# Gated memory block with ternary feed-forward: 61 unread TensorE products in three waits around the first gate products

## Chip, cores and metric

One core of one Trainium2 chip. The metric is the device time of one execution in microseconds, the median of several runs. Engines are named TensorE (PE in the profile, its weight loads PEld), VectorE (DVE), ScalarE (ACT), GpSimd (POOL) and SyncE (SP).

## What is computed

```python
def _wkv(time_decay, time_first, k, v):
    w = -jnp.exp(time_decay)
    u = time_first
...
    def step(carry, kv_t):
        y_t = (e1 * aa + e2 * vt) / (e1 * bb + e2)
...
    gate = bit_linear(x, w_gate)
    up = bit_linear(x, w_up)
    activated = up * jnp.square(jax.nn.relu(gate))
    activated = subln(activated, subln_weight)
    return bit_linear(activated, w_down)
x = x + jnp.tanh(g_xattn[0]) * _L0_xattn_ref(8, 256, 512, L0_xattn_time_decay, L0_xattn_time_first, _layernorm(x, axis=-1), ctx_2048)
x = x + jnp.tanh(g_ffn[0]) * _L0_ffn_ref(_layernorm(x, axis=-1), L0_ffn_w_gate, L0_ffn_w_up, L0_ffn_w_down, L0_ffn_subln_weight)
```

x is 8 x 256 x 512, the feed-forward width 2048, all float32. `bit_linear` rounds the activations of a row to 8-bit whole numbers by their largest magnitude, and a weight matrix to -1, 0 and 1 by the mean of its magnitudes, and multiplies the two.

## The kernel before

The work goes by batch element (`Batch(n)`, 8 of them), each with two halves s of 128 tokens. For each batch: the decay recurrence runs as a scan on VectorE over time, after TensorE has turned the exponentials (`turn_exp`, L366) to channels by time; ScalarE and GpSimd divide; TensorE turns the result back (`turn_y`, L375); VectorE adds it to x (`residual`, L884, output x in the profile); ScalarE, GpSimd and VectorE do the second layernorm (`ln2_...`; GpSimd's step on z is L1273) and its rounding; TensorE turns the rounded rows (`turn_xq`, L392), ScalarE copies them out (L610) as `xq_t`. Then come the gate and up products (`gate_up(b, s, j)`, L405 and L413, four chunks j of 512 columns, four products of 128 x 128 by 512 each), ScalarE's relu (L638) and square (L642), VectorE's product with the up bank (`act_chunk`, L923, output stage_b), GpSimd's product with the norm weights (`act_g_chunk`, L1312) and quantization (`quant`, L1348), TensorE's `turn_q` (L431) and `down` (L445), and the output.

In the first 60 us the three weight matrices are made ternary beside this. Their magnitudes are summed by ScalarE (L658) and VectorE (`weight_abs`, L1006); TensorE adds the sums over partitions (`weight_total(w)`, L475, in columns 4w to 4w+3 of `ps_out`); VectorE makes three small steps of it (`weight_scale(w)`, L1012 to L1018, each of which raises `w_scale` by one); then the matrices are rounded (L664, L1032, L1354) and cut to -1, 0, 1 (L670, L1025, L1362). `gate_up` on the first half waits for the ternary chunk that it reads.

Every engine's order is written out by hand, and every engine runs its own list strictly in that order, with semaphores between them. The place of the change is the head of TensorE's list, L481 to L498. Gate and up banks are three in rotation: gate of g in `ps_gu[2 * g % 3]`, up in `ps_gu[(2 * g + 1) % 3]`, so that the first four groups use banks 0, 1, 2 and 0. `ps_gu[2]` is thus first written by the second gate group. `ps_out` is used by the three totals, and from batch 1 on by `down`. `ident16` is a 16-bit identity matrix which GpSimd makes once at the start (`ident16_set`).

The functions that the change touches and what they call:

Of the kernel before, what the change touches and what calls it, by code (L numbers as in the profile page):

```python
# [28 lines left out]
P = 128  # L29
# [21 lines left out]
def build(nc, x, ctx_v, small, w_gate_t, w_up_t, w_down_t, subln, ident_in, out):  # L51
# [9 lines left out]
    with ExitStack() as stack:  # L61
        def sb(name, shape, dt=F32):
            return stack.enter_context(nc.sbuf_tensor(name, shape, dt))

        def psum(name):
            return stack.enter_context(nc.psum_tensor(name, [P, 512], F32))

        def sem(name):
            return stack.enter_context(nc.semaphore(name))
# [32 lines left out]
        ident16 = sb("ident16", [P, P], F16)  # L102
# [49 lines left out]
        ps_gu = [psum(f"ps_gu{i}") for i in range(3)]  # L152
# [7 lines left out]
        ps_out = psum("ps_out")  # L160
# [7 lines left out]
        ident16_set = sem("ident16_set")  # L168
# [10 lines left out]
        w_scale = sem("w_scale")  # L179
# [71 lines left out]
        def gate_bank(g):  # L251
            return ps_gu[2 * g % 3]

        def up_bank(g):
            return ps_gu[(2 * g + 1) % 3]
# [99 lines left out]
        def _(pe):  # L355
            def turn_exp(b, half):

                if half == 0:
                    pe.wait_ge(exp_done, SL * b.n + SL)
                if not (b.n == 0 and half == 0):  # L360
                    pe.wait_ge(terms_done, KT * b.n + 2 * half)
                for k in range(2):
                    for s in range(SL):
                        at = k * T + s * P
                        c = (2 * half + k) * P
                        last = pe.transpose(ps_exp[:, at:at + P], e_tok[:, s, c:c + P], ident[:, :])  # L366
                last.then_inc(exp_turned, 1)

            def turn_y(b, s):

                pe.wait_ge(y_done, b.n + 1)
                if not (b.n == 0 and s == 0):
                    pe.wait_ge(x2_done, SL * b.n + s)
                for k in range(KT):
                    last = pe.transpose(ps_y[:, k * P:(k + 1) * P], numer[:, k, s * P:(s + 1) * P], ident[:, :])  # L375
                last.then_inc(y_turned, 1)

            def turn_xq(b, s):

                pe.wait_ge(z_rounded, SL * b.n + s + 1)  # L380
                if b.n == 0 and s == 0:
                    pe.wait_ge(ident16_set, 1)
                if s == 0 and b.n > 1:
                    pe.wait_ge(q_t_ready[1], SL * b.n - 2)
                elif s == 0 and b.n == 1:
                    pe.wait_ge(xq_t_ready, 2)
                elif s == 1 and b.n > 0:
                    pe.wait_ge(q_t_ready[1], SL * b.n - 1)
                elif s == 1:
                    pe.wait_ge(xq_t_ready, 1)  # L390
                for k in range(KT):
                    last = pe.transpose(ps_xq[:, k, :], z_low[:, s, k * P:(k + 1) * P], ident16[:, :])  # L392
                last.then_inc(xq_turned, 1)

            def gate_up(b, s, j):
                g = NCH * (SL * b.n + s) + j
                new_weights, fresh = b.n == 0 and s == 0, b.n == 0 and s == 0 and j < 2
                if new_weights:
                    pe.wait_ge(w_ternary[0][j], 1)
                if j == 0:  # L400
                    pe.wait_ge(xq_t_ready, SL * b.n + s + 1)
                if g > 1:
                    pe.wait_ge(act_done, g - 1)
                for k in range(KT):
                    last = pe.matmul(gate_bank(g)[:, :], xq_t[:, b.parity, k, s * P:(s + 1) * P],  # L405
                                     wg[:, k, j * CH:(j + 1) * CH], start=(k == 0), stop=(k == KT - 1))
                last.then_inc(gate_ready, 1)
                if new_weights:
                    pe.wait_ge(w_ternary[1][j], 1)
                if g > 0:  # L410
                    pe.wait_ge(relu_done, g)
                for k in range(KT):
                    last = pe.matmul(up_bank(g)[:, :], xq_t[:, b.parity, k, s * P:(s + 1) * P],  # L413
                                     wu[:, k, j * CH:(j + 1) * CH], start=(k == 0), stop=(k == KT - 1))
                last.then_inc(up_ready, 1)
# [54 lines left out]
            def weight_total(w):  # L470

                if w > 0:
                    pe.wait_ge(w_scale, 3 * w)
                pe.wait_ge(w_abs_done[w], 4)
                pe.matmul(ps_out[:, 4 * w:4 * w + 4], ones[:, :], w_abs[:, w, :], start=True, stop=True)\  # L475
                    .then_inc(w_total, 1)

            pe.wait_ge(consts_set, 3)
            pe.wait_ge(ident_landed, 16)

# [5 lines left out]
            turn_y(Batch(0), 1)  # L486
            weight_total(1)
            turn_exp(Batch(1), 1)
            turn_xq(Batch(0), 0)
            gate_up(Batch(0), 0, 0)  # L490
            gate_up(Batch(0), 0, 1)
            weight_total(2)
            turn_y(Batch(1), 0)
            turn_xq(Batch(0), 1)
# [1002 lines left out]
```

## Time and profile before

| what | us |
|---|---|
| median of 3 runs | 262.27 |
| lowest and highest run | 262.17, 262.4 |
| the profiled execution, its own time | 262.24 |
| span of the profiled execution | 260.4 |
| TensorE, VectorE, ScalarE, GpSimd busy | 210.1, 226.6, 234.3, 209.3 |
| mean granted TensorE clock | 0.993 |

The span runs from the first to the last instruction; the 1.8 us between it and the execution's own time lie around it. A matmul's duration in the trace contains its way through the array, so that two in a row overlap: four 512-wide products of 379 ns each make a group of 1.04 us. A row of the timeline is a group of equal instructions: its start, the time from its start to its last end, and in brackets the idle time of the engine ahead of it with what ended it.

### The profile page before, as it was taken

What the parts mean: (1) busy time and instruction counts of PE and PEld (TensorE: products, weight loads), DVE (VectorE), ACT (ScalarE), POOL (GpSimd) and SP (SyncE); (2) the same over time, 40 slices, a digit from 0 to 9 for tenths busy, and PEclk for the clock granted to TensorE, in tenths of its full rate; (3) what the DMA queues carried; (4) which work ended last, traced back from release to release, by engine and by line L of the source; (5) the groups of instructions that cost most, each with busy time, mean ns of one, the idle gap of its engine ahead of it and who ended that gap; (6) DMA issues with size and microseconds to landing.
All of it is one profiled execution on the core that took longest, in us unless ns stands there. A gap on an engine that the chain in (4) does not pass through costs nothing.

```text
span 260.4 us, 4104 instructions
## 1 busy us (share of the span) xinstructions
PE 210.1 (81%) x1238; PEld 112.2 (43%) x1238; DVE 226.6 (87%) x376; ACT 234.3 (90%) x378; POOL 209.3 (80%) x281
## 2 busy tenths in 40 slices
PE   0112326596599989998999899989998999999985
PEld 0111212242245544554455445544654445444544
DVE  5888989999999999999999999999988866595681
ACT  5589999999999999999999999999999989798930
POOL 1305999989999988998899889989987899989720
PEclk9999999979999999999999999999999999999999
DMA  6999999240003012301140204010101010100112
GB/s 226 393 387 377 387 387 399 87 165 26 0 0 89 35 44 78 105 20 63 60 122 0 87 37 122 3 40 0 43 0 42 0 44 1 40 3 0 40 43 81
DMA packets 15637, 26.54 MB, mean 102 GB/s; under 512 B 896, under 2 KB 5376, under 8 KB 15488
## 3 DMA queue, kind: packets, MB, share of 16 engines
q1 hardware_dynamic: 15328, 26.22, 28.5%
q8 instruction: 10, 0.16, 0.3%
q10 hardware_dynamic: 288, 0.07, 0.1%
q14 instruction: 11, 0.09, 0.1%
HBM read 22.09 MB, written 4.19 MB: 101 GB/s over the span
## 4 chain that ended last, share of the span: by engine, by line
PE 64%; POOL 17%; DMA 5%; issue 4%; SPq 3%; DVE 3%; ACT 2%; POOLq 0%; DVEq 0%
PE ps_out L445 18%; PE ps_gu L405 18%; PE ps_gu L413 17%; PE ps_turn_q L431 5%; DMA v_in<-ctx_v 5%; POOL stage_b L1312 4%; POOL wu L1362 3%; SPq L288 3%; PE ps_y L375 2%; POOL ratio L1294 2%; PE ps_wkv L366 2%; POOL stage_b L1354 2%; POOL wg L1362 1%; ACT xq_t L610 1%; PE ps_turn_q L392 1%
## 5 line engine op out<-in xcount | busy, mean ns | idle before, releaser
L1312 POOL TENSOR_TENSOR stage_b<-stage_b,subln_b 128x512 f32<-128x512 f32 x63 | 80.1, 1290 | 0.6
L405 PE MATMUL ps_gu<-wg,xq_t 128*128 128x512 bf16 x256 | 67.4, 387 | 5.6 <-DVE stage_b L923 4.2
L413 PE MATMUL ps_gu<-wu,xq_t 128*128 128x512 bf16 x256 | 67.2, 386 | 1.3 <-POOL wu L1362 1.1
L445 PE MATMUL ps_out<-wd,stage_q 128*128 128x512 f16 x240 | 54.3, 379 | 0.4 <-DVE out_sb L1001 0.4
L923 DVE TENSOR_TENSOR stage_b<-ps_gu,relu_sq 128x512 f32<-128x512 f32 x64 | 43.6, 683 | 9.7 <-ACT relu_sq L642 7.5
L638 ACT ACTIVATE relu_sq<-ps_gu 128x512 f32<-128x512 f32 x64 | 37.8, 593 | 3.7 <-PE ps_gu L405 3.6
L642 ACT ACTIVATE relu_sq<-relu_sq 128x512 f32<-128x512 f32 x63 | 39.3, 628 | 0.6
L413 PEld LDWEIGHTS ps_gu<-wu,xq_t 128*128 128x128 bf16 x256 | 25.3, 100 | 33.2 <-issue 2.2
L928 DVE TENSOR_REDUCE am<-stage_b 128x1 f32<-128x2048 f32 x15 | 34.1, 2274 | 3.4 <-POOL stage_b L1312 3.4
L864 DVE TENSOR_TENSOR_SCAN hist<-decay_row,ps_wkv 128x1024 f32<-128x1024 f32 x16 | 36.5, 2279 | 0.2
L620 ACT ACTIVATE stage_q<-ps_turn_q 128x1024 f16<-128x1024 f16 x31 | 31.7, 1021 | 5.4 <-PE ps_turn_q L431 4.5
L405 PEld LDWEIGHTS ps_gu<-wg,xq_t 128*128 128x128 bf16 x256 | 23.1, 99 | 28.6 <-DVE stage_b L923 4.8
L445 PEld LDWEIGHTS ps_out<-wd,stage_q 128*128 128x128 f16 x240 | 23.2, 98 | 28.2 <-DVE out_sb L1001 0.6
L1348 POOL TENSOR_SCALAR stage_q<-stage_b,s 128x2048 f16<-128x2048 f32 x15 | 29.6, 1972 | 2.9 <-DVE s L992 1.7
L646 ACT ACTIVATE trash<-stage_b 128x2048 bf16<-128x2048 f32 x15 | 28.7, 1911 | 0.8 <-DVE stage_b L923 0.8
L366 PE MATMUL ps_wkv<-ident,e_tok 128*128 128x128 f32 x64 | 11.6, 312 | 15.1 <-ACT e_tok L583 10.4
L431 PE MATMUL ps_turn_q<-ident,stage_q 128*128 128x128 f16 x248 | 18.9, 219 | 5.8 <-ACT xq_t L610 3.9
L875 DVE SCALAR_TENSOR_TENSOR ratio<-ps_wkv,bonus,hist 128x512 f32<-128x512 f32 x32 | 22.5, 744 | 0.1
L431 PEld LDWEIGHTS ps_turn_q<-ident,stage_q 128*128 128x128 f16 x248 | 15.8, 98 | 12.0 <-issue 5.9
L1294 POOL TENSOR_TENSOR ratio<-ratio 128x1024 f32<-128x1024 f32 x8 | 18.9, 2363 | 1.0 <-ACT ratio L630 1.0
L366 PEld LDWEIGHTS ps_wkv<-ident,e_tok 128*128 128x128 f32 x64 | 9.1, 163 | 17.9 <-issue 9.6
L1001 DVE SCALAR_TENSOR_TENSOR out_sb<-ps_out,osc,x 128x512 f32<-128x512 f32 x15 | 11.2, 750 | 4.3 <-PE ps_out L445 3.4
(111 smaller groups left out, 345.3 us busy)
## 6 DMA issues: line engine op xcount, KB each, us to landing
x_in<-x SPq DMA_DIRECT2D x8, 512.0 KB, 3.7
v_in<-ctx_v SPq DMA_DIRECT2D x8, 512.0 KB, 4.5
stage_a<-w_gate_t SPq DMA_DIRECT2D x4, 1024.0 KB, 11.9
stage_b<-w_up_t SPq DMA_DIRECT2D x4, 1024.0 KB, 14.1
out<-out_sb SPq DMA_DIRECT2D x15, 256.0 KB, 2.1
stage_q<-w_down_t SPq DMA_DIRECT2D x2, 1024.0 KB, 14.4
stage_a<-w_down_t SPq DMA_DIRECT2D x2, 1024.0 KB, 9.0
subln_b<-subln SPq DMA_DIRECT2D x1, 1024.0 KB, 12.4
```

Source lines behind the costliest of these rows:

```text
L405: last = pe.matmul(gate_bank(g)[:, :], xq_t[:, b.parity, k, s * P:(s + 1) * P], wg[:, k, j * CH:(j + 1) * CH], start=(k == 0), stop=(k == ...
L413: last = pe.matmul(up_bank(g)[:, :], xq_t[:, b.parity, k, s * P:(s + 1) * P], wu[:, k, j * CH:(j + 1) * CH], start=(k == 0), stop=(k == KT ...
L431: last = pe.transpose(ps_q[:, i, :], q16[:, s, m * P:(m + 1) * P], ident16[:, :])
L445: last = pe.matmul(ps_out[:, :], q_t[:, s, m, :], wd[:, m, :], start=(m == 0), stop=(m == IT - 1))
L620: sc.activation(q_t[:, s, h * IT // 2:(h + 1) * IT // 2, :], ps_q[:, :, :], ACT.Copy, bias=-ROUND16)\
L638: sc.activation(relu_sq[:, j % 2, :], gate_bank(g)[:, :], ACT.Relu).then_inc(relu_done, 1)
L642: sc.activation(relu_sq[:, j % 2, :], relu_sq[:, j % 2, :], ACT.Square).then_inc(square_done[j], 1)
L864: ve.tensor_tensor_scan(hist[:, half, 1:], decay_row[:, half, :, :, :].rearrange("p i k t -> p (i k t)"), ps_wkv[:, :, :].rearrange("p i c ...
L923: ve.tensor_tensor(act[:, s, j * CH:(j + 1) * CH], up_bank(g)[:, :], relu_sq[:, j % 2, :], ALU.mult).then_inc(act_done, 1)
L928: ve.tensor_reduce(am3[:, s:s + 1], act_g[:, s, :], AX_X, ALU.max, apply_absolute_value=True)\
L1312: pool.tensor_tensor(act_g[:, s, c], act[:, s, c], subln_b[:, c], ALU.mult).then_inc(act_g_done, 1)
L1348: pool.tensor_scalar(q16[:, s, :], act_g[:, s, :], s2[:, s:s + 1], ROUND16, ALU.mult, ALU.add)\
```

## The change

A helper issues a number of products of the 16-bit identity with itself into the first 128 columns of a bank. Nothing reads what they write: the second gate group starts bank `ps_gu[2]` afresh, and `ps_out` is written afresh by the total after them, in its own columns, and later by `down`. It is called at three places of TensorE's list: 27 products before `turn_xq(Batch(0), 0)`, 10 behind it, and 24 between the second gate and up group and `weight_total(2)`, there behind an added wait for the sixth step of `w_scale`.

```diff
@@ -475,6 +475,12 @@
                 pe.matmul(ps_out[:, 4 * w:4 * w + 4], ones[:, :], w_abs[:, w, :], start=True, stop=True)\
                     .then_inc(w_total, 1)
 
+            def keep_busy(bank, count):
+
+                pe.wait_ge(ident16_set, 1)
+                for _ in range(count):
+                    pe.matmul(bank[:, 0:P], ident16[:, :], ident16[:, :], start=True, stop=True)
+
             pe.wait_ge(consts_set, 3)
             pe.wait_ge(ident_landed, 16)
 
@@ -486,9 +492,13 @@
             turn_y(Batch(0), 1)
             weight_total(1)
             turn_exp(Batch(1), 1)
+            keep_busy(ps_gu[2], 27)
             turn_xq(Batch(0), 0)
+            keep_busy(ps_gu[2], 10)
             gate_up(Batch(0), 0, 0)
             gate_up(Batch(0), 0, 1)
+            pe.wait_ge(w_scale, 6)
+            keep_busy(ps_out, 24)
             weight_total(2)
             turn_y(Batch(1), 0)
             turn_xq(Batch(0), 1)
```

TensorE's order in this place before, from the last transposes of batch 1's exponentials (L366) to the third gate group (operands by the program's names, output first):

```order
L366 MATMUL ps_wkv<-ident,e_tok 128x128 x4
L392 MATMUL ps_turn_q<-ident,z 128x128 x4
L405 MATMUL ps_gu<-wg,xq_t 128x512 x4
L413 MATMUL ps_gu<-wu,xq_t 128x512 x4
L405 MATMUL ps_gu<-wg,xq_t 128x512 x4
L413 MATMUL ps_gu<-wu,xq_t 128x512 x4
L475 MATMUL ps_out<-w_abs,ones 128x4
L375 MATMUL ps_y<-ident,ratio 128x128 x4
L392 MATMUL ps_turn_q<-ident,z 128x128 x4
L405 MATMUL ps_gu<-wg,xq_t 128x512 x4
```

The same place with the change:

```order
L366 MATMUL ps_wkv<-ident,e_tok 128x128 x4
L482 MATMUL ps_gu<-ident 128x128 x27
L392 MATMUL ps_turn_q<-ident,z 128x128 x4
L482 MATMUL ps_gu<-ident 128x128 x10
L405 MATMUL ps_gu<-wg,xq_t 128x512 x4
L413 MATMUL ps_gu<-wu,xq_t 128x512 x4
L405 MATMUL ps_gu<-wg,xq_t 128x512 x4
L413 MATMUL ps_gu<-wu,xq_t 128x512 x4
L482 MATMUL ps_out<-ident 128x128 x24
L475 MATMUL ps_out<-w_abs,ones 128x4
L375 MATMUL ps_y<-ident,ratio 128x128 x4
```

The three rows of L482 are new; every other instruction of TensorE keeps its place among the rest, and the lists of the other engines are the same.

## Rows read from the trace of the kernel before

**Rows 1.** The page: TensorE to GpSimd busy, and the chain that ended last.
```profile
PE 210.1 (81%) x1238; PEld 112.2 (43%) x1238; DVE 226.6 (87%) x376; ACT 234.3 (90%) x378; POOL 209.3 (80%) x281
PE 64%; POOL 17%; DMA 5%; issue 4%; SPq 3%; DVE 3%; ACT 2%; POOLq 0%; DVEq 0%
```

**Rows 2.** The chain in order of time: start, us, what.
```profile
43.21 3.75 POOL wu L1362 x2
...
81.37 0.66 PE ps_y L375 x4
```

**Rows 3.** The timeline of TensorE: start, us, instruction, idle before and releaser.
```profile
35.28 0.56 PE L475 MATMUL ps_out<-w_abs,ones 128*128 128x4 f32 x2 [4.46 <-DVE w_abs L1006]
35.70 1.09 PE L366 MATMUL ps_wkv<-ident,e_tok 128*128 128x128 f32 x4
39.75 0.61 PE L392 MATMUL ps_turn_q<-ident,z 128*128 128x128 f16 x4 [2.95 <-ACT z L603]
41.73 1.87 PE L405 MATMUL ps_gu<-wg,xq_t 128*128 128x512 bf16 x4 [1.37 <-ACT xq_t L610]
43.39 1.65 PE L413 MATMUL ps_gu<-wu,xq_t 128*128 128x512 bf16 x4
...
47.02 1.04 PE L413 MATMUL ps_gu<-wu,xq_t 128*128 128x512 bf16 x4 [1.12 <-POOL wu L1362]
49.58 0.36 PE L475 MATMUL ps_out<-w_abs,ones 128*128 128x4 f32 x2 [1.52 <-DVE w_abs L1006]
...
51.30 1.75 PE L405 MATMUL ps_gu<-wg,xq_t 128*128 128x512 bf16 x4 [0.54 <-DVE stage_b L923]
52.84 1.91 PE L413 MATMUL ps_gu<-wu,xq_t 128*128 128x512 bf16 x4
...
63.04 1.04 PE L405 MATMUL ps_gu<-wg,xq_t 128*128 128x512 bf16 x4 [2.04 <-DVE stage_b L923]
...
70.97 0.62 PE L431 MATMUL ps_turn_q<-ident,stage_q 128*128 128x128 f16 x8 [1.81 <-POOL stage_q L1348]
```

**Rows 4.** Stretches: length, TensorE busy (instructions), granted clock, DMA share, GB/s.
```profile
51.50:54.80 3.30, 3.30 (x10) 0.50 0.79 274
61.00:63.00 2.00, 0.00 (x0) 1.00 0.00 0
70.90:80.90 10.00, 9.91 (x58) 1.00 0.00 0
```

**Rows 5.** The timeline of ScalarE, 45 to 54 us.
```profile
45.59 1.06 ACT L638 ACTIVATE relu_sq<-ps_gu 128x512 f32<-128x512 f32 x2
...
52.46 0.58 ACT L610 ACTIVATE xq_t<-ps_turn_q 128x512 bf16<-128x512 f16 x1
53.09 0.60 ACT L638 ACTIVATE relu_sq<-ps_gu 128x512 f32<-128x512 f32 x1
```

**Rows 6.** The timeline of VectorE, 49 to 59 us.
```profile
49.97 0.16 DVE L1012 TENSOR_REDUCE w_tot<-ps_out 128x1 f32<-128x4 f32 x1 [0.42 <-PE ps_out L475]
...
51.07 0.74 DVE L884 SCALAR_TENSOR_TENSOR x<-ps_y,tanh_g,x_in 128x512 f32<-128x512 f32 x1
...
55.03 0.67 DVE L923 TENSOR_TENSOR stage_b<-ps_gu,relu_sq 128x512 f32<-128x512 f32 x1
...
58.35 0.69 DVE L923 TENSOR_TENSOR stage_b<-ps_gu,relu_sq 128x512 f32<-128x512 f32 x1 [0.19 <-ACT relu_sq L642]
```

**Rows 7.** GpSimd's waits from 49 to 82 us: total, times, longest; all rows.
```profile
POOL z L1273 <- DVE x L884: 0.5, 1, 0.5
POOL kap L1286 <- POOL kap_cube L1282: 0.2, 1, 0.2
```

**Rows 8.** L405 to 72 us (ns min/median/max), and the page's groups of L431.
```profile
L405 PE MATMUL ps_gu<-wg,xq_t x35: 379/379/634, 41.7 to 71.9; 128*128 128x512 bf16 x35
...
L431 PE MATMUL ps_turn_q<-ident,stage_q 128*128 128x128 f16 x248 | 18.9, 219 | 5.8 <-ACT xq_t L610 3.9
...
L431 PEld LDWEIGHTS ps_turn_q<-ident,stage_q 128*128 128x128 f16 x248 | 15.8, 98 | 12.0 <-issue 5.9
```

## The prediction

> **What bounds the kernel now.** I read the page first [rows 1]. No engine is alone at the top: TensorE is busy for 81% of the span, VectorE for 87%, ScalarE for 90%, GpSimd for 80%. The chain that ended last gives TensorE 64% and GpSimd 17%, so the two share the path and the question is which of them holds it where the change acts, between 36 and 60 us. The chain in order of time has the answer in two halves: nearly unbroken GpSimd work from 43 to 81 us, then TensorE work to the end; one early piece and the turning point are shown [rows 2].
>
> Next the timeline of TensorE [rows 3]. Up to 60 us it is a queue full of holes, and the holes are the three waits in which the change puts its products: after the transposes that start at 35.70 and take 1.09 us (end 36.79) until 39.75; after those that start at 39.75 (end 40.36) until 41.73; after the second up product, which starts at 47.02 (end 48.06), until 49.58. The last is released by VectorE's weight sum.
>
> Then the granted clock by stretches [rows 4]. It is 0.50, the 1.2 GHz level, from 51.5 to 54.8 us, and 1.00, the 2.4 GHz level, in the other stretches shown. The clock column says nothing of the start of the kernel; there durations speak: four 512-wide products take 1.87 us at 41.73 and 1.91 us at 52.84, against 1.04 us at 47.02. So the engine ran slow up to some point inside the group that begins at 43.39, fast after it, slow once more within the group at 51.30, and fast from about 54.9 on. The two slow stretches with real products in them are what the change can shorten: about 41.7 to 44.6 and 51.5 to 54.9, 2.9 and 3.4 us. At the fast level their work would take half, which is a gain **on TensorE's own queue** of 1.45 + 1.7 = 3.15 us.
>
> **Whether anyone waits for those products.** In the first stretch, nobody. The second up product could not start before 47.02, since GpSimd made its ternary weights until then (1.12 us idle, released by L1362) [rows 3]; ScalarE reads both gate banks at 45.59 in its own order, with no idle time before it [rows 5]. A faster first stretch makes the hole before 47.02 longer.
>
> In the second stretch there is one reader that starts close behind. The last of the four gate products starts one slow pitch (0.43 us, below) before the up products at 52.84 and lasts 0.634 us [rows 8], so it ends at 53.05, and ScalarE's relu starts at 53.09; the operation before it ends at 52.46 + 0.58 = 53.04 [rows 5]. ScalarE's neighbours overlap by about 0.1 us (two relus take 1.06 us at 45.59, one 0.58 to 0.60), so the relu could start at 52.94: 0.15 us are to be had. VectorE's product at 55.03 shows no idle time before it, so the up product (end 54.75) doesn't hold it; the one at 58.35 waited 0.19 us for ScalarE and would inherit the 0.15 us [rows 6].
>
> Now GpSimd [rows 7]. Its last wait for another engine is the 0.5 us before 51.94, for VectorE's x (L884). From there to 82 us the waits view lists one more, 0.2 us on its own result. It works through its own queue until TensorE, at 70.97, waits 1.81 us for its quantized activations (L1348) [rows 3]. From 70.9 to 80.9 TensorE is busy for 9.91 of 10.00 us [rows 4]. What TensorE, ScalarE or VectorE win after 51.94 is therefore lost at the latest at 70.97. And the x at 51.07 goes back, without a hole in VectorE but 0.42 us for TensorE's answer, to the weight sum that ended at about 49.5: TensorE's total at 49.58, VectorE's three small steps from 49.97, one activation product, then x [rows 6]. That stretch ran at full clock already (49.58 lies before the fall). **The point from which the whole tail hangs is 49.58, and the change cannot make it earlier.**
>
> **The change, term by term.** The 61 products are 128 wide, 16-bit, each with its weight load.
>
> 1. The 27. The clock is low there. Price of one: a quarter of the pitch of a slow 512-wide product. At 52.84 four take 1.91 us and one alone 0.634 us, the longest of its kind [rows 3, 8]: (1.91 - 0.634) / 3 = 0.425 us, and a quarter of that is 0.106 us. So 27 x 0.106 = 2.87 us, from at most 36.79 to 39.66. The transposes start at 39.75. Cost 0, cover 0.1 us; and ScalarE's order gives some more behind it, since the gate products waited for its eviction until 41.73, not for the transposes that ended at 40.36.
> 2. The 10. 10 x 0.106 = 1.06 us, from 40.36 to 41.42, before 41.73. Cost 0.
> 3. The first gate and up products at the fast level: gain 1.45 us on TensorE, 0 on the path, because of 47.02.
> 4. The added wait for the sixth scale step holds nothing: the sixth step is the scale of the up weights, without which GpSimd could not have been writing their ternary form at 43.21 [rows 2]. Behind it in the queue stand the 24 products, the total, the transposes of y.
> 5. The 24. At full clock eight transposes of the same form take 0.62 us, one 0.219 us: (0.62 - 0.219) / 7 = 0.057 us each [rows 3, 8]. 24 x 0.057 = 1.38 us, from 48.06 to at most 49.44, against 49.58. Cost 0, with 0.14 us of cover. At the low level they take 24 x 0.106 = 2.54 us, to 50.60, and the cover is gone. Between the two I take the fast value, since the products at 47.02 ran fast.
> 6. The fall at about 51.5 avoided: 1.7 us on TensorE, 0.15 us on ScalarE, 0 at the end. The bounds are 0 and 1.7 us; I take 0, being nearest to the 1.81 us wait at 70.97 and GpSimd's closed row of work.
>
> Sum: 0 against the profiled execution's own 262.24 us, 0.03 us below the median of the runs shown. Forecast **262.2 us**, with its own range 261.9 to 262.5, which are the 0.15 us of item 6 and the spread of the runs shown (262.17 to 262.4), doubled.
>
> **Rivals.** A measurement of this kernel can tell 0.2% (0.5 us) from no change.
>
> *Slower: the 24 run at the low level.* The change speeds up the first gates, and so opens a hole. Three groups of four stand between 41.73 and the hole. A fast group takes 1.04 us with its last product's end (at 47.02), and 0.22 us a product without it ((1.04 - 0.379) / 3), so the three take 12 x 0.22 + 0.16 = 2.8 us and end at about 44.5. TensorE is then idle until 47.02, for 2.5 us. The longest holes that the clock survived are shorter: 2.0 us before 63.04 and 1.8 us before 70.97 [rows 3, 4]. It fell after 47.9 to 51.3, in which the engine did two small products for the total and eight transposes. If the clock falls around the new hole, the 24 last until 50.60 and the total's pair takes 0.56 us (as at 35.28) instead of 0.36: VectorE's w_tot goes from 49.97 to 51.1, the x, GpSimd and all the rest by 1.1 us. 263.3 us; 264.2 if the up product before them is slow too (0.86 us more). It decides once the 24 cost over 1.5 us. Against it: four full-width products stand on either side of the hole, and the 24 are inside the time that follows. Chance 0.17. On the fall after 47.9: the Trainium skill (TensorE: Matmul & The Clock Gate, "Part 4: PE-mode transpose") says that transposes don't count as busy time of the engine in the same way. By that rule the eight transposes did not help the clock there, and real products on both sides of the new hole would; without it this rival is likelier.
>
> *Faster: the slow products lie on the path.* If ScalarE's earlier relu is worth more than I see, for instance because GpSimd and VectorE collide less when VectorE's work shifts (GpSimd's L1312 is on the chain throughout), up to the 1.7 us of item 6 come through: 260.5 us. Against it are the 2.0 us hole before 63.04, in which TensorE gives back any lead, and the closed row of GpSimd. Chance 0.14.
>
> *Slower: the weight loads show.* Each of the 24 has its own load of 0.098 us [rows 8]. If a load is not hidden behind the product before it, the pitch is 0.098 us instead of 0.057: 24 x 0.098 = 2.35 us, to 50.41, and the path moves by 0.83 us, to 263.1 us. The eight transposes, with loads of the same length, kept 0.057 us, which speaks against it. Chance 0.03. A rule that leans this way: the Trainium skill (TensorE: Matmul & The Clock Gate, "Back-to-back issue gap") gives about 81 ns each for sustained pairs of weight load and 128-wide product; by it the 24 take 1.94 us, end at 50.0 and cost 0.4 us.
>
> *The change doesn't do what it says.* The clock falls all the same, somewhere after the 24, with only a total, transposes and a wait ahead of it. Items 3 and 6 are worth nothing to the end in either case, so 262.2 us too. Chance 0.06.
>
> **How the numbers follow.** The forecast has 0.60. Its own chance and the 0.06 of the change that does nothing make 0.66 for no change; 0.17 + 0.03 is 0.20 for slower; faster has 0.14. The predicted time is the forecast's. The range takes in the forecast's 261.9 to 262.5 and reaches up to the slower rival, 263.3; left out are the faster case (0.14) and the 24 slow behind a slow up product.
>
> **What would show each step.** Right: groups of 27, 10 and 24 in the timeline; the transposes still at about 39.7; the first gate products in 1.04 us from about 41.7; an idle TensorE from about 44.5 to 47.0; the total at about 49.6; no stretch at 0.50 between 51 and 55 us; GpSimd's z (L1273) at about 51.9; TensorE waiting longer before 63.0 and as before at about 71. Wrong: the total at 50.6 or later with the 24 in over 2 us (the slower rival), or GpSimd's z at its old place and TensorE's wait for L1348 ending earlier than 70.9 (the faster one).

## The result, and the profile after

The changed kernel takes 263.09 us, the median of 22 executions, against 262.14 us for 22 of the kernel before: a ratio of 1.0028 with a 95% interval of 1.0018 to 1.0038 (the two medians alone give 1.0036). It is slower: the interval lies wholly above 1, and its centre above the 0.2% that the prediction named as the limit.

The median hides a split that matters for the cause. The kernel before lies between 261.74 and 262.40 us. Of the changed kernel's 22 executions, 9 lie at 262.03 to 262.55 and 13 at 262.98 to 263.51. So one program has two times, about 1.1 us apart. The profiled execution (263.28 us, span 261.5) is of the longer group. Below, "long" means over 262.9 us.

Beside each execution's time stands its mean granted clock. It leaves out the start of the kernel, where the products ran slow while the clock column said 1.00. A mean of 0.999 or 1.000 goes with no low stretch in the traces, 0.993 with one (the kernel before, the changed kernel), 0.987 with two (e7 below), 0.980 with three times as much (e1). The kernel before had no fall in 15, about one in 36 and about two in 36 of the 87 executions for which this mean is listed, so the trace of [rows 4] shows one of its courses. Of the changed kernel's executions the four without a fall took 262.03 to 262.55 us, and all 13 long ones had at least one.

TensorE's timeline in it, to be read against [rows 3]. Lines behind the change are ten higher than before in the other engines' code (L884 is L894 now, L1273 is L1283, L1348 is L1358); the new products are L482.

```profile
36.48 3.09 PE L482 MATMUL ps_gu<-ident 128*128 128x128 f16 x27
39.65 0.40 PE L392 MATMUL ps_turn_q<-ident,z 128*128 128x128 f16 x4
39.88 0.72 PE L482 MATMUL ps_gu<-ident 128*128 128x128 f16 x10
41.63 1.02 PE L405 MATMUL ps_gu<-wg,xq_t 128*128 128x512 bf16 x4 [1.03 <-ACT xq_t L620]
...
46.93 1.89 PE L413 MATMUL ps_gu<-wu,xq_t 128*128 128x512 bf16 x4 [2.55 <-POOL wu L1372]
48.61 2.13 PE L482 MATMUL ps_out<-ident 128*128 128x128 f16 x24
50.58 0.34 PE L475 MATMUL ps_out<-w_abs,ones 128*128 128x4 f32 x2
...
71.98 0.62 PE L431 MATMUL ps_turn_q<-ident,stage_q 128*128 128x128 f16 x8 [1.98 <-POOL stage_q L1358]
```

The 27 fit in their wait, the transposes are not late, the first gate group is fast (1.02 us, before 1.87). Then TensorE is idle for 2.55 us where it was idle for 1.12. The second up group, fast before, takes 1.89 us, the 24 begin about 0.8 us later for it and last 2.13 us, and the total stands at 50.58 instead of 49.58. The clock in the hole, in the stretch that holds the up group and most of the 24, and behind it (columns: length; busy and instructions of TensorE, its loads, VectorE, ScalarE, GpSimd; granted clock; DMA share; GB/s):

```profile
44.50:46.80 2.30, 0.00 (x0) 0.00 (x0) 2.30 (x3) 2.30 (x6) 2.30 (x2) 0.94 0.71 272
46.60:49.80 3.20, 2.87 (x16) 1.76 (x17) 2.85 (x4) 3.20 (x5) 3.13 (x4) 0.50 0.05 12
50.00:53.30 3.30, 2.65 (x28) 1.96 (x27) 2.27 (x7) 1.97 (x2) 1.69 (x2) 1.00 0.81 251
```

The clock falls at the end of the hole, to the 1.2 GHz level, and the place where it was low before, 51.5 to 54.8 [rows 4], is high now. VectorE and GpSimd then show who waits, against [rows 6, 7]:

```profile
50.96 0.16 DVE L1022 TENSOR_REDUCE w_tot<-ps_out 128x1 f32<-128x4 f32 x1 [1.51 <-PE ps_out L475]
...
52.06 0.74 DVE L894 SCALAR_TENSOR_TENSOR x<-ps_y,tanh_g,x_in 128x512 f32<-128x512 f32 x1
```

```profile
POOL z L1283 <- DVE x L894: 1.6, 1, 1.6
POOL kap L1296 <- POOL kap_cube L1292: 0.2, 1, 0.2
```

VectorE's wait for the total grows from 0.42 to 1.51 us, x goes from 51.07 to 52.06, GpSimd's wait for x from 0.5 to 1.6 us, and TensorE gets its quantized activations at 71.98 instead of 70.97. The 1.0 us is unchanged from 49.6 to 72. The chain of waits now runs through the new products themselves:

```profile
46.93 1.89 PE ps_gu L413 x4
48.82 1.93 PE ps_out L482 x24
50.74 0.19 PE ps_out L475 x2
...
50.96 0.17 DVE w_tot L1022
```

### The profile page after: what moved, and what is told of

It reads as the page before. It is cut to its first block, busy times and chain, and to the rows that moved or that the text cites. A ratio compares the mean times of both kernels' runs of the same rounds, so it can differ in the third digit from the quotient of the medians.

```text
span 261.5 us, 4227 instructions
## 1 busy us (share of the span) xinstructions
PE 213.0 (81%) x1299; PEld 116.9 (45%) x1299; DVE 226.5 (87%) x376; ACT 234.4 (90%) x378; POOL 210.2 (80%) x281
## 4 chain that ended last, share of the span: by engine, by line
PE 66%; POOL 13%; ACT 6%; issue 5%; DMA 4%; DVE 4%; SPq 1%; POOLq 0%; DVEq 0%; ACTq 0%
PE ps_out L445 18%; PE ps_gu L413 18%; PE ps_gu L405 18%; PE ps_turn_q L431 5%; DMA stage_a<-w_gate_t 4%; POOL wu L1372 2%; POOL stage_b L1322 2%; PE ps_y L375 2%; POOL ratio L1304 2%; ACT wg L668 2%; POOL stage_a L1364 2%; POOL stage_b L1364 2%; PE ps_wkv L366 2%; POOL wg L1372 1%; ACT xq_t L620 1%
## 5 line engine op out<-in xcount | busy, mean ns | idle before, releaser
L1322 POOL TENSOR_TENSOR stage_b<-stage_b,subln_b 128x512 f32<-128x512 f32 x63 | 81.2, 1307 | 0.6
L405 PE MATMUL ps_gu<-wg,xq_t 128*128 128x512 bf16 x256 | 65.8, 379 | 6.2 <-DVE stage_b L933 5.2
L405 PEld LDWEIGHTS ps_gu<-wg,xq_t 128*128 128x128 bf16 x256 | 22.8, 98 | 28.8 <-DVE stage_b L933 5.4
L1358 POOL TENSOR_SCALAR stage_q<-stage_b,s 128x2048 f16<-128x2048 f32 x15 | 29.6, 1976 | 2.9 <-DVE s L1002 1.6
L431 PE MATMUL ps_turn_q<-ident,stage_q 128*128 128x128 f16 x248 | 18.9, 219 | 6.0 <-ACT xq_t L620 3.9
L366 PE MATMUL ps_wkv<-ident,e_tok 128*128 128x128 f32 x64 | 11.6, 312 | 14.9 <-ACT e_tok L593 10.3
L431 PEld LDWEIGHTS ps_turn_q<-ident,stage_q 128*128 128x128 f16 x248 | 15.8, 98 | 12.2 <-issue 5.9
L366 PEld LDWEIGHTS ps_wkv<-ident,e_tok 128*128 128x128 f32 x64 | 9.1, 163 | 17.7 <-issue 9.4
```

The lines of the kernel that those rows point to most:

```text
L431: last = pe.transpose(ps_q[:, i, :], q16[:, s, m * P:(m + 1) * P], ident16[:, :])
L1322: pool.tensor_tensor(act_g[:, s, c], act[:, s, c], subln_b[:, c], ALU.mult).then_inc(act_g_done, 1)
L1358: pool.tensor_scalar(q16[:, s, :], act_g[:, s, :], s2[:, s:s + 1], ROUND16, ALU.mult, ALU.add)\
```

## Experiments

**First theory (A):** the 24, when the clock is low for them, delay the weight total, and that is the whole loss; the fall in itself costs nothing. Rivals: B, the low clock itself costs (slow up group, total and transposes of y); C, the fillers ahead of the first gate cost.

**e1_no24: without the 24**

```diff
             gate_up(Batch(0), 0, 1)
-            pe.wait_ge(w_scale, 6)
-            keep_busy(ps_out, 24)
             weight_total(2)
```

> The 27 and the 10 stay, the 24 and their added wait are gone. Theory A (the 24, run at the low clock level, are what costs; the fall itself costs next to nothing): the clock still falls in some executions around the hole before the second up product, which then takes 1.9 instead of 1.0 us, but ends by 48.8 and the total stays at 49.5 to 49.6; 262.1 to 262.4 us, no execution above 262.7. Rival B (what costs is the clock itself being low for the second up product, the total and the transposes of y): as the changed kernel, about 263.1 us. Rival C (the fillers ahead of the first gate cost, through the transposes or the eviction): also 263 us, with the first gate later than 41.8.

Measured: 262.32 us (262.10 to 262.61, 11 executions), ratio 1.0004 (0.9995 to 1.0013), none of them long. The profiled one happens to show the fall in the same hole:

```profile
46.81 1.89 PE L413 MATMUL ps_gu<-wu,xq_t 128*128 128x512 bf16 x4 [2.56 <-POOL wu L1370]
49.35 0.56 PE L475 MATMUL ps_out<-w_abs,ones 128*128 128x4 f32 x2 [0.65 <-DVE w_abs L1014]
49.77 1.09 PE L375 MATMUL ps_y<-ident,ratio 128*128 128x128 f32 x4
...
51.28 1.87 PE L405 MATMUL ps_gu<-wg,xq_t 128*128 128x512 bf16 x4
```

```profile
46.90:53.50 6.60, 5.95 (x20) 2.86 (x21) 5.91 (x12) 5.99 (x8) 5.82 (x5) 0.50 0.44 147
64.00:67.20 3.20, 3.16 (x12) 1.77 (x12) 3.20 (x3) 3.14 (x8) 2.84 (x5) 0.50 0.00 0
```

Here the up group, the total's pair, the transposes of y and the third gate group are all at the low level, the clock falls a second time at about 64, and the execution takes 262.30 us. The other ten have mean granted clocks of 0.980 to 0.993, so the clock fell in every one of the eleven, and none is long. B and C are out: the low clock between 46.9 and 53.5 costs at most some tenths, and so do the 27 and the 10.

**e2_only24: without the 27 and the 10**

```diff
-            keep_busy(ps_gu[2], 27)
             turn_xq(Batch(0), 0)
-            keep_busy(ps_gu[2], 10)
             gate_up(Batch(0), 0, 0)
```

> The 27 and the 10 are gone, the 24 stay. Theory A: the first gates run slow as before, the hole before the second up product is 1.1 us again, the clock stays high through it and the 24 run in 1.4 us, done before 49.5; the total at 49.6; 262.1 us in nearly every execution, and no stretch at the low level at 51 to 55 us, without any gain. If the 24 cost in themselves, at any clock: 262.6 us or more, with the total later than 49.7.

Measured: 262.21 us (261.90 to 263.32, 12 executions), ratio 1.0005 (0.9997 to 1.0014). Eleven as expected; one, the profiled one, is long, which A did not foresee. Its first part is what A says: the hole is short, the 24 fast, the total in time.

```profile
46.93 1.04 PE L413 MATMUL ps_gu<-wu,xq_t 128*128 128x512 bf16 x4 [1.15 <-POOL wu L1370]
47.81 1.50 PE L482 MATMUL ps_out<-ident 128*128 128x128 f16 x24
49.47 0.36 PE L475 MATMUL ps_out<-w_abs,ones 128*128 128x4 f32 x2 [0.16 <-DVE w_abs L1014]
51.19 1.02 PE L405 MATMUL ps_gu<-wg,xq_t 128*128 128x512 bf16 x4 [0.54 <-DVE stage_b L931]
...
70.88 0.62 PE L431 MATMUL ps_turn_q<-ident,stage_q 128*128 128x128 f16 x8 [1.99 <-POOL stage_q L1356]
71.34 1.45 PE L405 MATMUL ps_gu<-wg,xq_t 128*128 128x512 bf16 x4
72.58 1.91 PE L413 MATMUL ps_gu<-wu,xq_t 128*128 128x512 bf16 x4
...
76.91 3.62 PE L445 MATMUL ps_out<-wd,stage_q 128*128 128x512 f16 x16
```

```profile
69.00:70.80 1.80, 0.00 (x0) 0.00 (x0) 1.80 (x3) 1.80 (x2) 1.80 (x1) 1.00 0.00 0
71.90:75.10 3.20, 3.20 (x15) 1.57 (x13) 3.17 (x4) 2.94 (x3) 3.20 (x4) 0.50 0.00 0
```

The reader is to see a second place. The hole before 71 is 1.99 us here and was 1.81 [rows 3]; the clock falls behind it, and now TensorE has no more holes to hide the slow products in. The first down products start at 76.91, 1.4 us later than in the kernel before:

```profile
75.51 3.61 PE L445 MATMUL ps_out<-wd,stage_q 128*128 128x512 f16 x16
```

The second group of them starts at 91.43 instead of 90.36, and this 1.1 us stays to the end. The hole is wider because the third gate group was fast (1.02 us at 51.19, before 1.75): ScalarE and VectorE run some 0.15 us ahead, the last gate and up groups before the hole with them, and GpSimd, which ends the hole, does not. That the clock fell because of these 0.18 us is not shown: the profiled executions of e4 and e10 below have the same hole of 1.99 us, and the clock stayed high behind it.

**e3_twelve: 12 instead of 24**

```diff
-            keep_busy(ps_out, 24)
+            keep_busy(ps_out, 12)
```

> 24 products become 12. Theory A: even at the low level 12 take 1.3 us, so they end by 49.9 at the latest and usually about 0.2 us after the weight sum (up product slow, streaming ends 48.6, 12 x 0.107 to 49.9): loss at most 0.3 us, 262.1 to 262.5 us, no execution near 263.3. Rival B: 263.1 us as with 24.

Measured: 262.52 us (261.96 to 263.51, 12 executions), ratio 1.0013 (1.0001 to 1.0024). Better than with 24, but three executions are at 263.27, 263.37 and 263.51, which A excluded, and three more at 262.58 to 262.79. All six had a fall (mean clock 0.987 or 0.993); which of them come from the 12 at the low level and which from the second place is not shown. The profiled one has the clock high throughout and takes 261.96 us.

**e4_hole and e10_hole_again: the opened hole filled too**

```diff
-            def gate_up(b, s, j):
+            def gate_up(b, s, j, between=0):
...
                 last.then_inc(gate_ready, 1)
+                if between:
+                    pe.wait_ge(w_scale, 6)
+                    keep_busy(ps_out, between)
...
-            gate_up(Batch(0), 0, 1)
-            pe.wait_ge(w_scale, 6)
+            gate_up(Batch(0), 0, 1, between=42)
             keep_busy(ps_out, 24)
```

> 42 more of the products between the second gate group and the second up group, in the hole that the change opened (1 x 42 x 0.057 = 2.4 us of 2.55 us). Theory A: the clock stays high through the hole in nearly every execution, the 24 take 1.4 us and are done before the weight sum, the total is at 49.5 to 49.6, and the time is that of the kernel before, 262.1 us, with one narrow group of executions. The whole first and second slow stretch is then gone from TensorE, 3.15 us of its time: if any of that lay on the path, the time is below 261.7. If it isn't the hole that lets the clock fall, the executions split as in the changed kernel, and the median is about 263.

Measured: 262.25 us (261.85 to 263.56, 12 executions), ratio 1.0012 (0.9999 to 1.0025). Eight are where the kernel before is, one is at 262.83 and three are at 263.41 to 263.56. The profiled one (262.15 us) has the clock high from its first rise to the end:

```profile
44.16 2.51 PE L485 MATMUL ps_out<-ident 128*128 128x128 f16 x42
46.84 1.04 PE L416 MATMUL ps_gu<-wu,xq_t 128*128 128x512 bf16 x4 [0.18 <-POOL wu L1374]
47.72 1.50 PE L485 MATMUL ps_out<-ident 128*128 128x128 f16 x24
49.39 0.36 PE L478 MATMUL ps_out<-w_abs,ones 128*128 128x4 f32 x2 [0.17 <-DVE w_abs L1018]
```

So the 3.15 us that TensorE can save in the two slow stretches bring nothing at the end that can be measured. A was too small a theory for the rest.

**Second theory (A2):** two places cost, the 24 behind the hole before the second up group, and TensorE's dense work behind the hole before 71. The second run of the same kernel was made for their number.

> The kernel with the hole before the second up group filled and the hole before 71 left open, once more, for the number of its slow executions: by A2 some one in four at 263.3 to 263.5, from the fall at about 71 us alone; if the earlier three in twelve were chance, none.

Measured: 262.19 us (261.69 to 263.44, 12 executions), ratio 1.0005 (0.9993 to 1.0018), two long ones, at 263.42 and 263.44. In both runs together 5 of 24 are long.

**e5_hole_71: the hole before 71 filled as well**

```diff
+            pe.wait_ge(w_scale, 9)
+            keep_busy(ps_out, 22)
             turn_q(Batch(0), 0, 0)
```

> The filled hole of the run before (42 more products ahead of the second up group), and 22 more of the products ahead of the first turn of quantized activations, in TensorE's wait of 2.0 us before 71 us. Theory A2 (there are two places where the clock can fall with a cost: the hole before the second up group, whose price is the 24 at half speed, and the hole before 71, which the change widened from 1.8 to 2.0 us by making TensorE and ScalarE early, and whose price is TensorE's dense work after it at half speed): both are filled, so no execution above 262.8, median 262.1 to 262.2. Rival: the executions at 263.4 of the filled hole come from the 24 after all, in some positions of the clock; then they stay, one in four.

Measured: 262.22 us (262.14 to 262.42, 11 executions), ratio 1.0005 (0.9996 to 1.0013), none long. In the profiled one the clock falls at about 63 for a while, and the time is 262.20 us.

**e6_all_holes: the remaining holes too**

```diff
+            pe.wait_ge(w_scale, 9)
+            keep_busy(ps_out, 20)
             gate_up(Batch(0), 1, 2)
...
+            keep_busy(ps_out, 10)
             gate_up(Batch(0), 1, 3)
```

> As the run before it, with 20 more products in the hole before 63 us and 10 in the one before 67, so that no hole of TensorE over 1.2 us is left between 36 and 72 us. A2: the clock is never low after its first rise; narrow group at 261.9 to 262.2, about 0.1 us better than the kernel before at most, since nothing of TensorE's work between 42 and 71 is waited for. If the time falls below 261.6, slow products in this stretch did lie on the path in part of the executions.

Measured: 262.10 us (261.61 to 262.24, 11 executions), ratio 0.9998 (0.9989 to 1.0006). The clock never falls in the profiled execution, the mean clock of the others is 0.999 or 1.000 too, and nothing is gained that can be told from no change.

**e7_change_71: the changed kernel with only the hole before 71 filled**

```diff
             gate_up(Batch(0), 1, 3)
+            pe.wait_ge(w_scale, 9)
+            keep_busy(ps_out, 22)
             turn_q(Batch(0), 0, 0)
```

> The changed kernel with the 22 products in the hole before 71 alone; the hole before the second up group stays. A2: the share of slow executions falls but stays near one half, all of them with the 24 at half speed: two groups, 262.1 and 263.2 us, median anywhere between. If the hole before 71 is no cause, the share stays at 14 in 22; if it is the only one, no slow execution is left.

Measured: 263.27 us (262.04 to 263.61, 12 executions), ratio 1.0033 (1.0018 to 1.0048); 8 of 12 are long, where I expected a smaller share than the changed kernel's 13 of 22. The hole before the second up group is thus enough for the loss. That the hole before 71 has a part in the changed kernel's loss is not shown by this run. In the profiled execution (263.45 us) all 24 are at the low level:

```profile
46.95 1.32 PE L413 MATMUL ps_gu<-wu,xq_t 128*128 128x512 bf16 x4 [2.54 <-POOL wu L1374]
48.06 2.77 PE L482 MATMUL ps_out<-ident 128*128 128x128 f16 x24
50.62 0.52 PE L475 MATMUL ps_out<-w_abs,ones 128*128 128x4 f32 x2
```

**e9_48: the late total at the high clock**

e5_hole_71 with 48 products in place of the 24:

```diff
-            keep_busy(ps_out, 24)
+            keep_busy(ps_out, 48)
```

> Both costly holes filled, and 48 products instead of 24 ahead of the total. The clock is high for them in every execution: 48 x 0.057 = 2.75 us, from 47.8 to 50.6, 1.1 us beyond the weight sum. If the tail hangs on the total alone and at any clock, every execution is 1.0 to 1.1 us longer than with 24: 263.2 to 263.3 us in one narrow group. If the loss of the changed kernel came from the low clock as such, and not from the late total, the time stays at 262.2.

Measured: 263.21 us (263.12 to 263.26, 4 executions), ratio 1.0039 (1.0024 to 1.0053): one narrow group, 0.99 us above e5.

```profile
47.82 2.84 PE L485 MATMUL ps_out<-ident 128*128 128x128 f16 x48
50.50 0.34 PE L478 MATMUL ps_out<-w_abs,ones 128*128 128x4 f32 x2
```

This is the cleanest proof, though of four executions only: the clock is high in the profiled one (1.00 from 36 to 100 us), the total is at 50.50 as in the changed kernel's 50.58, and the time is that of its long group. The two executions with a mean clock of 0.999 and 1.000 took 263.15 and 263.12 us. In all other versions and the kernel before, 61 executions have such a mean, and none took over 262.55 us. So long executions were seen without a fall only where the 48 made the total late. What costs at this first place is when the total comes, whatever delays it.

**e8_swap_all: x first on VectorE**

All holes filled as in e6, and:

```diff
-            act_chunk(Batch(0), 0, 0)
             residual(Batch(1), 0)
+            act_chunk(Batch(0), 0, 0)
```

> All holes filled, and on VectorE the residual of batch 1 (x, L884) ahead of the first activation product instead of behind it. If the tail hangs on x through GpSimd's z, as the prediction read it, then z starts as soon as GpSimd is free, 0.4 to 0.5 us earlier than before, and the time falls by as much: 261.6 to 261.8 us. The activation product goes 0.65 us later and with it the third gate group; at the high clock level that group still ends before ScalarE's relu. If another chain is close behind, 262.0 or more.

Measured: 262.02 us (261.53 to 262.14, 11 executions), ratio 0.9997 (0.9988 to 1.0005). The expected gain did not come. GpSimd's z starts 0.55 us earlier than before, at 51.39 instead of 51.94, and the lead holds for a long way: GpSimd's next wait, for ScalarE's sum of squares, ends at 54.30, and the step behind it stood at 54.92 before; its last product with the norm weights ahead of the quantization starts at 66.86 instead of 67.58.

```profile
51.39 0.69 POOL L1290 TENSOR_SCALAR z<-x,sum 128x512 f32<-128x512 f32 x1
...
54.30 0.19 POOL L1277 TENSOR_SCALAR ve<-ssq 128x1 f32<-128x1 f32 x1 [0.97 <-ACT trash L614]
...
68.76 1.98 POOL L1365 TENSOR_SCALAR stage_q<-stage_b,s 128x2048 f16<-128x2048 f32 x1 [0.62 <-DVE s L1009]
```

Then it waits 0.62 us for VectorE's scale, and its quantization starts at 68.76, only 0.18 us earlier than the 68.94 of the kernel before. Before, that scale (L992) started at 68.03 and was done at 68.24, 0.70 us ahead of the quantization, so it did not stand close behind. In this version it is itself late and starts at 68.45. The first line is of the kernel before, the second of this one:

```profile
52.34 1.36 DVE L1032 TENSOR_SCALAR stage_a<-stage_a,w_inv 128x2048 f32<-128x2048 f32 x1
...
52.31 2.10 DVE L1049 TENSOR_SCALAR stage_a<-stage_a,w_inv 128x2048 f32<-128x2048 f32 x1
```

VectorE's rounding step took 2.10 instead of 1.36 us, while GpSimd's product beside it took 1.27 instead of 2.24. What GpSimd won by the swap, VectorE lost, and the two meet at the quantization. Why the two steps changed their durations no run shows. The experiment therefore does not say what an earlier x alone would bring. None of these versions is faster than the kernel before by more than its interval.

## Why the prediction was wrong

Item by item, as the prediction numbered them.

Items 1 and 2 held. The 27 took 3.09 us with their tail, (3.09 - 0.314) / 26 = 0.107 us each (0.314 us is the longest product of this form at the low level), and the transposes stood at 39.65. Item 4 held: behind the added wait the 24 followed the up group at once. Item 3 held in both halves: TensorE won its time, nobody waited for it, and the hole behind it was 2.55 us against the 2.5 us worked out.

**Item 5 is the step that failed.** It took the fast price for the 24 "since the products at 47.02 ran fast". They ran fast in the kernel before, with a hole of 1.12 us ahead of them; item 3 of the same change made that hole 2.55 us. The duration was read from a row whose condition the change removes. The two prices themselves were right: 24 took 1.50 us at the high level, (1.50 - 0.219) / 23 = 0.056 us each, and 2.77 us at the low one, 0.107 us each. So was the place: 1.52 us of cover. The rival had the mechanism with its price (263.3 us; the long group lies at 262.98 to 263.51) but a chance of 0.17. In the runs 13 of 22 executions were long. The two that were traced, one of the changed kernel and one of e7, went that way; for the others it is argued from their times and from e1, e4 and e5. The reason given against it, real products on either side of the hole, did not protect the clock.

The rival's price was for all 24 and the total's pair at the low level. In the execution with the trace the clock came back during the 24, but the up group ahead of them was slow too, and the two differences nearly cancel: 1.0 instead of 1.1 us. (The rival's own terms, 1.02 us for the total's start and 0.20 for its pair, add up to 1.2; in e7, where all 24 are slow, the pair ends 1.2 us later than before.)

**Item 6** was right in its sum but left out a consequence. The 0.15 us on ScalarE are there, and no gain reaches the end (e4, e6). But "lost at the latest at 70.97" took a lead for harmless. The lead widens the hole before 71 from 1.81 to 1.99 us, and e2's trace shows the clock falling behind it, in TensorE's dense work. Of the versions with that hole widened and the 24 fast or kept short, e2, e3, e4 and e10, 9 of 48 executions are long; of those with it filled as well, e5, e6 and e8, 0 of 33. That e2's profiled execution lost its time there is shown; that the other eight did is argued from these counts, as it is that the wider hole makes the fall likelier. In the kernel before one of 109 executions was long, at 263.31 us; its trace is not there to say why.

That everything hangs on the total's 49.58 was right for delays (e9). For gains it stays open, since e8 made x early and VectorE's scale late at once.

The rival of visible weight loads is out: the pitch is 0.056 us in e2 and e4, not the 0.098 us of a load, nor the 81 ns of the Trainium skill (TensorE: Matmul & The Clock Gate, "Back-to-back issue gap"). The faster rival is out by e6. What the Trainium skill (TensorE: Matmul & The Clock Gate, "Part 4: PE-mode transpose") says of transposes, that they don't count as busy time in the same way, is left open here: with 24 ordinary products put ahead of the same eight transposes the clock held to 54.8 (e2), but they also filled the wait of 1.52 us there, and no run replaced the transposes themselves. What the prediction drew from it for the new hole did not hold: ordinary products stood on both sides, and the clock fell behind 2.55 us.

The median of 263.09 us lay inside the stated range, which had been stretched for this rival; the direction was wrong, and that it lay inside is owed to the stretch and not to the forecast's working.

## What to carry to other kernels

Before you price an instruction by a row of the old trace, ask under which clock that row ran and whether the change alters what came before it. Work that is put ahead of a wait to hold the clock up must fit under the wait at the low level as well, or it becomes the wait; here 12 at 0.107 us each would have fitted into the 1.52 us behind a fast up group, and 24 did not. And speeding up an engine that nobody waits for moves its idle time together into a longer hole, here from 1.12 to 2.55 us, after which its clock may be low just where somebody does wait.

## What the hardware showed that was not expected

The clock doesn't fall equally often in every execution of one program, as the mean clocks above show. In the single profiled executions it was low from about 51.5 to 54.9 us before, from 46.5 to 49.9 with the change, at 46.9 to 53.5 and 64.0 to 67.2 in e1, at 71.9 to 75.1 in e2, at 63.0 to 66.2 in e5, at 48.0 to 50.9 and 65.0 to 68.0 in e7, and after its first rise never in those of e3, e4, e6, e8, e9 and e10. Soon behind holes of 2.0 us the clock was low in some (e1's before 63.1, e2's before 70.9) and not in others (before 63.04 in [rows 3, 4], before 70.81 in e4). A single trace thus shows one of several courses. What a fall costs depended on its place: in the medians 0.0 to 0.1 us where TensorE waits for others (e1, e5), about 1.0 to 1.1 us where it or its fillers stand on the path (the changed kernel, e2).
